# Delta-rule attention and MoE block: new values begin with a transpose, keys spread by ScalarE, another order of work

### Which function is being tuned?

```python
def step(carry, xs):                       # per chunk of C tokens
    W_t, W_avg = carry
    T = jnp.tril(Bi @ KiT, k=-1)
    inv = jnp.linalg.inv(eyeC + T)
    Ui = inv @ (Vi - Bi @ W_t)             # the new values
    W_new = W_t + KiT @ Ui
    ...
    O_i = Qi @ W_avg * a + Qi @ W_t * c + T_mat * (Qi @ KiT) @ Ui
...
o = o * jax.lax.rsqrt(jnp.mean(o * o, axis=-1, keepdims=True) + 1e-06) * rms_w
o = o.reshape(B, L, Dm)
return o @ Wout.T + bout
```

### What was edited?

The new values begin with a transpose of X in place of a product of X with minus the identity, so they have the other sign, and so have the state, its average and the outputs of the recurrence; the output weights are multiplied by -1 once at the start. Each half chunk's product with the state still adds to the same bank. `KT` and GpSimd's spread are gone: ScalarE copies the transposed keys with four copies of 32 partitions each straight into the diagonal blocks of `KTb`, whose rest is cleared once at the start. The order of all items is another one.

```diff
--- before.py
+++ after.py
@@ -93,38 +93,38 @@
 
 
 PLACES = dict(
-        solve=(141, 147, 155, 157, 158, 161, 167, 170, 173, 176, 177, 182, 186, 187, 188, 192, 195, 198, 199, 201,
-        203, 207, 208, 210, 215, 219, 220, 222, 224, 226),
-        usum=(236, 243, 287, 335),
-        S=(225, 252, 286, 336),
-        u1=(234, 254, 290, 338),
-        ffn=(394, 398, 402, 408, 416, 417, 422, 423, 425, 426, 433, 437, 440, 442, 443, 448, 450, 451, 452, 455, 459,
-        462, 464, 467, 468, 469, 473, 480, 483, 487, 493, 497, 499, 506, 512, 514, 517, 519, 524, 528, 531, 538, 539,
-        545, 548),
-        rep=(239, 261, 305, 341),
-        stage=(175, 191, 248, 327),
-        O=(245, 278, 318, 346),
-        osquare=(348,),
-        osum=(351,),
-        onorm=(356,),
-        w1=(238, 263, 296, 360),
-        oT=(363,),
-        xout=(367,),
-        ln1=(35,),
-        xn1=(39,),
-        carry=(42,),
-        keys=(212, 240, 260, 329),
-        prep=(46, 49, 51, 61, 70, 86, 104, 107, 127, 131, 137, 142, 148, 150, 152, 154),
-        ln2=(384,),
-        xn2=(388,),
-        Z=(247, 277, 307, 390),
-        u0=(229, 244, 272, 331),
-        conv=(63, 66, 75, 79),
-        w0=(232, 251, 282, 333),
-        inverse=(90,),
-        mix=(95,),
-        cross=(97, 98, 100, 101, 102, 112, 113, 122, 124, 126, 136, 143, 144, 145, 156),
-        route=(466,),
+        osum=(334,),
+        solve=(123, 128, 129, 137, 139, 140, 142, 146, 148, 152, 157, 160, 161, 165, 166, 168, 171, 173, 177, 178,
+        179, 183, 185, 187, 188, 189, 192, 193, 197, 199),
+        Z=(231, 244, 285, 336),
+        ffn=(379, 385, 390, 394, 397, 399, 402, 406, 409, 412, 414, 416, 425, 426, 428, 431, 434, 436, 438, 439, 442,
+        446, 447, 456, 458, 461, 466, 479, 481, 484, 487, 488, 489, 493, 504, 509, 510, 515, 524, 525, 528, 529, 532,
+        535, 536),
+        onorm=(339,),
+        w1=(211, 240, 283, 341),
+        oT=(347,),
+        xout=(349,),
+        ln1=(17,),
+        xn1=(19,),
+        carry=(29,),
+        prep=(33, 38, 43, 46, 53, 70, 85, 88, 103, 109, 115, 119, 121, 130, 133, 135),
+        u0=(203, 222, 260, 298),
+        ln2=(371,),
+        w0=(206, 229, 263, 308),
+        xn2=(374,),
+        S=(208, 233, 277, 318),
+        u1=(209, 236, 274, 316),
+        conv=(47, 54, 57, 61),
+        usum=(215, 219, 262, 310),
+        keys=(156, 216, 256, 284),
+        rep=(217, 246, 287, 325),
+        O=(225, 253, 301, 329),
+        stage=(144, 164, 226, 305),
+        mix=(67,),
+        cross=(71, 76, 81, 83, 84, 87, 90, 98, 99, 101, 106, 111, 125, 126, 136),
+        inverse=(74,),
+        route=(448,),
+        osquare=(330,),
 )
 
 def order():
@@ -243,7 +243,6 @@
         KX = sb("KX", 2, GB, 4, CT)
         QX = sb("QX", 2, GB, 4, CT)
         QZ = sb("QZ", 2, GB, CT)
-        KT = sb("KT", P)
         KTb = sb("KTb", 2, GB, P)
         Uh = sb("Uh", HALVES, P)
         UF = sb("UF", P)
@@ -306,8 +305,8 @@
         ffn_act, exp_done, std_ready, std2_ready, xT_high, x2T_high = (
             count(n, "act") for n in ("ffn_act", "exp_done", "std_ready", "std2_ready", "xT_high", "x2T_high"))
 
-        xb_ready, gram_done, q_staged, k_spread, u_summed, y_ready = (
-            count(n, "pool") for n in ("xb_ready", "gram_done", "q_staged", "k_spread", "u_summed", "y_ready"))
+        xb_ready, gram_done, q_staged, u_summed, y_ready = (
+            count(n, "pool") for n in ("xb_ready", "gram_done", "q_staged", "u_summed", "y_ready"))
 
         prep_ps, k_ps, u_ps, s_ps, w_ps, rep_ps, o_ps, z_ps, oT_ps, xo_ps, ffn_ps = (
             count(n, "pe") for n in ("prep_ps", "k_ps", "u_ps", "s_ps", "w_ps", "rep_ps", "o_ps", "z_ps",
@@ -459,8 +458,7 @@
                     pe.wait_ge(kt_sb, done(n.at(NJ, j)))
                 pe.wait_ge(w_sb, done(n.at(2 * NJ, c - 1)))
                 fresh = s == 0 and c == 0
-                mm = pe.matmul(ps_a[:, 0:P], X[:, v, 0, j, :], minus_ident, start=True, stop=fresh,
-                               skip_group_check=True)
+                mm = pe.transpose(ps_a[:, 0:P], X[:, v, 0, j, :], ident)
                 if not fresh:
                     for b in range(GB):
                         r = slice(CT * b, CT * (b + 1))
@@ -480,7 +478,7 @@
 
             def state(n, s, j, h):
                 pe.wait_ge(u_sb, done(n.at(2 * NJ, 2 * j + h)))
-                pe.wait_ge(k_spread, done(n.at(NJ, j)))
+                pe.wait_ge(kt_sb, done(n.at(NJ, j)))
                 if j == 0 and h == 0:
                     pe.wait_ge(w_sb, done(n.at(2 * NJ, -1)))
                 add_states(ps_w, j, Uh[:, h, :], s == 0 and j == 0 and h == 0).then_inc(w_ps, 1)
@@ -669,8 +667,11 @@
 
             def keys(n, j):
                 act.wait_ge(k_ps, done(n.at(NJ, j)))
-                act.wait_ge(k_spread, done(n.at(NJ, j - 1)))
-                act.copy(KT[:, :], ps_a[:, 0:P]).then_inc(kt_sb, 1)
+                act.wait_ge(z_ps, done(n.at(NJ, j - 2)))
+                for b in range(GB):
+                    r = slice(CT * b, CT * (b + 1))
+                    ins = act.copy(KTb[r, j % 2, b, :], ps_a[r, 0:P])
+                ins.then_inc(kt_sb, 1)
 
             def new_values(n, j, h):
 
@@ -774,6 +775,7 @@
             dve.memset(eps[:, 1:2], EPS_RMS)
             dve.memset(pre[:, :, :, :], 0.0)
             dve.memset(silu[:, 1, :], 0.0)
+            dve.memset(KTb[:, :, :, :], 0.0)
             dve.memset(score[:, :, :], -1.0)
             dve.memset(want[:, :, :], -1.0).then_inc(cleared, 1)
             dve.wait_ge(cleared, 1)
@@ -782,7 +784,7 @@
                 if part == 0:
                     dve.wait_ge(const_in, 16)
                     dve.wait_ge(weight_in, 32)
-                    dve.tensor_scalar(wout_s[:, :], wout, rmsw, None, ALU.mult).then_inc(ready, 1)
+                    dve.tensor_scalar(wout_s[:, :], wout, rmsw, -1.0, ALU.mult, ALU.mult).then_inc(ready, 1)
                 cols = SPLIT_COLS[part]
                 dve.wait_ge(w_high_in, part + 1)
                 dve.tensor_tensor(w_low[:, cols], whole[:, cols], w_high[:, cols], ALU.subtract).then_inc(weights_split, 1)
@@ -1094,12 +1096,6 @@
                     pool.tensor_tensor(QX[:, s, b], over(Qj[:, b], 1, 4), groupmask.rearrange("p (h t) -> p h t", t=CT), ALU.mult)
                 pool.tensor_tensor(QZ[:, s], Qj, over(neg_inv_tri[:, NJ * rs + j, :], 1, GB), ALU.mult).then_inc(q_staged, 1)
 
-            def spread(n, j):
-
-                pool.wait_ge(z_ps, done(n.at(NJ, j - 2)))
-                pool.wait_ge(kt_sb, done(n.at(NJ, j)))
-                pool.tensor_tensor(KTb[:, j % 2], over(KT[:, :], 1, GB), over(batchmask, 2, P), ALU.mult).then_inc(k_spread, 1)
-
             def usum(n, s, j):
 
                 pool.wait_ge(u_sb, done(n.at(2 * NJ, 2 * j + 1)))
@@ -1133,8 +1129,6 @@
                         cross(m, u, j)
                     elif kind == "stage":
                         stage(m, u, sm, j)
-                    elif kind == "keys":
-                        spread(m, j)
                     elif kind == "usum":
                         usum(m, sm, j)
                     elif kind == "ffn" and FFN[j][0] == "down" and FFN[j][1] % 3 == 2:
```

### Where does the old version spend its time?

One profiled execution on the slowest core, in us unless ns is written; L12 is line 12 of the kernel. 1 busy time (PEld: TensorE's weight loads), 2 busy tenths in 40 slices (PEclk: granted clock), 3 DMA queues, 4 the chain that ended last, 5 costly groups with the idle time before them and its releaser, 6 DMA issues.

```text
span 1580.5 us, 44148 instructions
## 1 busy us (share of the span) xinstructions
PE 1351.2 (85%) x16560; PEld 1026.4 (65%) x16560; DVE 1201.0 (76%) x2201; ACT 716.4 (45%) x1637; POOL 903.2 (57%) x1396
## 2 busy tenths in 40 slices
PE   2447698998979898998989899898989989898987
PEld 1134467676766767766676778567676767667776
DVE  4574879798797979779797978869797887977532
ACT  3122244555454554545445454535445454544354
POOL 0507457564656767455675746457575646567333
PEclk9997698999989999999989999899989999898989
DMA  3000000000000000000000000000000000000000
GB/s 144 0 8 1 1 2 9 7 2 15 2 15 2 15 2 2 15 4 15 2 15 2 2 16 2 15 4 15 2 6 11 2 15 2 8 2 8 2 8 7
DMA packets 5408, 16.26 MB, mean 10 GB/s; under 512 B 576, under 2 KB 576, under 8 KB 4800
## 3 DMA queue, kind: packets, MB, share of 16 engines
q1 hardware_dynamic: 5184, 13.28, 2.3%
HBM read 9.09 MB, written 4.19 MB: 8 GB/s over the span
## 4 chain that ended last, share of the span: by engine, by line
PE 63%; DVE 19%; issue 11%; ACT 4%; POOL 2%; DMA 1%; DVEq 0%; ACTq 0%; SPq 0%; POOLq 0%
PE ps_f L394 8%; PE ps_prep L433 8%; PE ps_f L395 7%; PE ps_f L396 7%; DVE X L887 6%; PE ps_b L450 4%; PE ps_b L492 4%; DVE tmp L885 3%; PE ps_f L564 3%; DVE cv L850 3%; PE ps_f L565 3%; PE ps_a L467 2%; PE ps_w L477 2%; PE ps_a L462 2%; PE ps_prep L394 2%
## 5 line engine op out<-in xcount | busy, mean ns | idle before, releaser
L994 DVE TENSOR_TENSOR hid<-silu,ps_f 128x512 f32<-128x512 f32 x240 | 163.7, 682 | 135.8 <-PE ps_f L396 106.2
L394 PE MATMUL ps_f<-x2T_high,w_low 128*128 128x512 f32 (+1 forms) x496 | 254.1, 512 | 3.6 <-issue 1.8
L1108 POOL TENSOR_TENSOR UF<-Uh 128x128 f32<-128x128 f32 x64 | 45.9, 718 | 333.9 <-ACT Uh L680 333.9
L885 DVE TENSOR_TENSOR tmp<-G,X 128x960 f32<-128x960 f32 (+14 forms) x240 | 216.6, 903 | 24.6 <-POOL G L1083 13.2
L887 DVE TENSOR_TENSOR X<-X,tmp 128x960 f32<-128x960 f32 (+14 forms) x240 | 219.5, 915 | 3.1
L727 ACT ACTIVATE wsum<-ps_f,mixw 128x128 f32<-128x128 f32 x576 | 163.9, 370 | 107.2 <-PE ps_f L565 86.4
L733 ACT ACTIVATE silu<-ps_f 128x512 f32<-128x512 f32 x240 | 142.8, 595 | 143.3 <-PE ps_f L396 99.9
L564 PE MATMUL ps_f<-w_all,hid 128*128 128x128 f32 x1024 | 202.4, 279 | 0.9 <-DVE hid L994 0.9
L565 PE MATMUL ps_f<-w_all,hid 128*128 128x128 f32 x1024 | 198.9, 276 | 0.0
L395 PE MATMUL ps_f<-x2T_low,w_high 128*128 128x512 f32 (+1 forms) x496 | 197.9, 399 | 0.0
L396 PE MATMUL ps_f<-x2T_high,w_high 128*128 128x512 f32 (+1 forms) x496 | 197.7, 399 | 0.0
(11 more groups left out here) (130 smaller groups left out, 2726.7 us busy)
## 6 DMA issues: line engine op xcount, KB each, us to landing
xin<-in_x SPq DMA_DIRECT2D x16, 256.0 KB, 2.7
out_y<-x SPq DMA_DIRECT2D x16, 256.0 KB, 2.1
hid<-in_split SPq DMA_DIRECT2D x1, 1925.0 KB, 12.8
w_all<-in_weights SPq DMA_DIRECT2D x1, 1352.5 KB, 8.6
c_all<-in_consts SPq DMA_DIRECT2D x1, 1243.0 KB, 5.6
hid<-in_split SPq DMA_DIRECT2D x1, 256.0 KB, 5.8
```

Source lines behind the costliest of these rows:

```text
L394: pe.matmul(o, lhs[1], rhs[0], start=True, stop=False)
L885: solve_chain.step(dve.tensor_tensor(tmp[:, :, :, 0:m], over(Ts, 1, 2), over(Xu[:, :, :, s], 3, m), ALU.mult))
L994: dve.tensor_tensor(hid[:, k, :], silu[:, k % 2, :], bank[:, :], ALU.mult).then_inc(ffn_dve, 1)
```

### How fast was the old version?

| | before |
|---|---|
| time, median of 3 | 1579.49 us (1579.17 to 1580.94) |
| profiled execution: time, span | 1582.61 us, 1580.5 us |
| PE busy | 1351.2 us (85%) |
| DVE busy | 1201.0 us (76%) |
| POOL busy | 903.2 us (57%) |
| ACT busy | 716.4 us (45%) |
| chain that ended last, by engine | PE 63%, DVE 19%, issue 11%, ACT 4%, POOL 2% |
| mean granted TensorE clock | 0.935 |

### What was expected?

The prediction took TensorE to set the pace mid-segment (63% of the chain of waits) and VectorE in other stretches (19%). It summed 1579.5 - 21 - 2 + 2 = 1558.5 us and predicted 1558 us, range 1532 to 1585.

### Faster or slower?

Faster: a run takes 5.8% less time than it did.

| | before | after |
|---|---|---|
| time, median | 1579.69 us (1579.17 to 1580.94) | 1487.93 us (1486.3 to 1489.45) |
| ratio | | 0.9418, 95% interval 0.9402 to 0.9434 |
| span of the profiled execution | 1580.5 us | 1486.5 us |
| PE busy, PE not busy | 1351.2, 229.3 us | 1300.6, 185.9 us |
| mean granted TensorE clock | 0.935 | 0.973 |

The kernel is 92 us faster, outside the range of 1532 to 1585 us. The spans differ by 94 us: TensorE is busy 51 us less and stands 43 us less. The clock has two levels, 1.2 and 2.4 GHz, so a mean of 0.935 over 1580.5 us is about 2 x 0.065 x 1580.5 = 205 us at the lower one, and 0.973 over 1486.5 us about 80 us. By the clock's records some 51 of the 205 and 38 of the 80 us lie in the first 190 us, the start-up.

The account below looks back on a forecast made before the run.

Parts of the forecast that it names:

- the new order is worth no more than 15 us either way, since solve, keys and FFN shift together: Order of all items: solve, keys and FFN roughly keep their distances, so no more than 15 us either way; largest unknown.
- GpSimd's spread gives little, since TensorE waited 1.3 us for KTb: GpSimd's queue: losing 64 spreads of 1.04 us and the hop from ScalarE gives perhaps 2 us.
- the transpose is one instruction of half the length of the pair, 28 us of work, 21 of them on the path: New values on TensorE: 0.22 us less in each of 128 products, 28 us of work, three quarters counted, 21 us.
- ScalarE's four copies cost 2 us net: Keys on ScalarE: four copies of about 0.27 us for one, 0.8 us more before kt_sb; 2 us taken back.
- The way to the other side: VectorE's solve against conv and FFN: TensorE stands 2.5 us longer in 16 segments, 40 us, ending at 1598 us; slower 0.12.

### Why was the prediction wrong?

It forecast 1558 us, by summing what each part of the change would be worth in the waits of the kernel before; measured were 1488 us. The direction was right, for reasons that the forecast gave no time to.

**The main cause is a pair.** The new order is worth 85 us only together with the keys' spread on ScalarE. Medians of the combinations that were run:

| code | old order | new order |
|---|---|---|
| as before | 1580 us | 1671 us |
| transpose only | 1568 us | not tried |
| spread by ScalarE only | 1590 us | 1494 us |
| both | 1573 us | 1488 us |

Neither order nor spread gains alone; together they take 1580 to 1494 us, 86 of the 92 us. The transpose adds the last 6. Not tried was the new order with the spread on GpSimd, but ahead of the work that blocks it there.

**Step "the new order is worth no more than 15 us either way, since solve, keys and FFN shift together".** This is the step that failed. With the new code the order was worth 85 us, with the old code it cost 90. Its reason fails in the diff itself. Solve moves 18 to 27 places earlier and the last FFN product only 12. So within a step of 167 places the last FFN product stood 12 places before the end of solve (47 and 59) and stands 3 behind it (35 and 32); the transposes of xn, the next step's normalized input, began 13 places before solve's end (46) and begin one behind it (33). The keys of the first chunk move by 56 places, those of the third by 4. What this changes is how VectorE's solve is dealt out against TensorE's FFN products. Before, TensorE stood once per step for xn and then for xT_low, the low part of the transposed input, and in that stretch the granted clock fell to 1.2 GHz (0.66 of 2.4 GHz over the 10 us around it); about 205 us ran at the lower clock in all, some 51 of them in start-up. After, solve ends before the next step's xT_low, TensorE still has FFN products and the first new values for that stretch, the wait for xT_low went from 42 to 1.4 us, and about 80 us ran at the lower clock, 38 of them in start-up. With the new code under either order the instructions are the same: TensorE stands 44 us less in the new one and is busy 39 us less. With only solve and the last FFN products put back into the old sequence, the new kernel took 1626 us, and the wait for the end of solve rose from 23 to 88 us: that interleaving is needed in the new order. But it isn't a piece that can be transplanted: in the old order the same interleaving made 1641 us of 1573, and the new sequence of the stretch around the transposes of xn made 1614, each time with new or longer waits, of about 30 to 100 us each, in place of the old one. What else of the new order is needed wasn't isolated.

**Step "GpSimd's spread gives little, since TensorE waited 1.3 us for KTb", the spread keys.** Right for the old order, where moving the spread alone cost 9 us, and wrong for the new one, where it was worth 177 us (1671 to 1494). A wait of 1.3 us is a property of the order. In the new order GpSimd has `mix` (which makes X) and six products of `cross` (the products from which solve's coefficients are summed) in its queue ahead of the spread of one chunk per step; with the old code TensorE stood for it 118 us in all, 15 times, up to 9.4 us. In one such step the spread's input was ready at 689.44 us, and the spread started at 698.6, just as the six products ended. The Trainium skill, "TensorE: Matmul & The Clock Gate", section "Architectural detail: the array is 16× 32×32, not 1× 128×128", says that each of GpSimd's cores works its queue strictly first in, first out; the trace of that kernel agrees. ScalarE has nothing of the kind in its queue at that point: in the new kernel the same chunk's copies were done at 711.8 us, while GpSimd was only beginning `mix`. That GpSimd is rid of 67 us of work is not the point: under the old order that relief gave no time.

**Step "the transpose is one instruction of half the length of the pair, 28 us of work, 21 of them on the path".** The mechanism is right and the size too large: the instructions took 38.5 us in place of 56.9, 18 us less, since the one is about as long as each of the two was (301 and 305 ns). Alone it gave 12.8 us; in the new order 6, for 17 us less busy TensorE (1317.5 to 1300.6), since the rest came back as waits.

**Step "ScalarE's four copies cost 2 us net".** The copies took 255 ns each, near the 270 forecast, 65.3 us in all. Under the old order TensorE waited 12.8 us for them before the matmuls of a chunk's first new values, and under the new order none of those matmuls waited for them. But with the spread moved alone TensorE's whole standing time was no longer than before (226.8 and 229.3 us), so why that kernel was 9 us slower isn't shown.

**The way to the other side** was that VectorE's solve might collide with the rest and cost 40 us. That mechanism is real, with the sign turned: it was the kernel before that paid for it, with up to 2.9 us in each of 16 steps, 42 us in all, for xT_low, which VectorE reached late among the items of solve.

### What carries over to other kernels?

Where every engine works off a static order, the worth of moving an operation to another engine can't be read from its waits under the old order: it is also a place in another queue, and it may be what allows an order that couldn't be used before. When a diff changes the order and the engine of an operation together, walk the queue of each engine in the new order past the dependent items, and ask what stands ahead of the operation. And a hole closed by moving its neighbours often reopens where the same slow chain is waited for next, so try an order as a whole.

### What did the runs show of the hardware?

VectorE's instructions with both inputs in SBUF get longer where they run beside GpSimd's, those with one in PSUM don't. X of 128x512 took 939 ns on average in the kernel before where GpSimd worked for over nine tenths of the instruction's time (13 of them), and 677 ns with the new interleaving in the old order where it worked for under a tenth (15); `hid` took 678 beside GpSimd and 684 without, in the kernel before. X of solve (both in SBUF) took 915 ns before, 881 with the spread moved alone, 883 with the order alone and 832 with both; `hid` of the experts (one input from PSUM) 682 before and 680 after. The Trainium skill, "SBUF — State Buffer", section "Who interferes with whom", says that a VectorE instruction with two SBUF inputs contends with a GpSimd instruction that reads SBUF, over a shared pair of ports that one of them holds at a time. These runs agree in which instructions change; how the two share the ports no run here shows. The two groups of solve before and after:

```profile
L887 DVE TENSOR_TENSOR X<-X,tmp 128x960 f32<-128x960 f32 (+14 forms) x240 | 219.5, 915 | 3.1
L885 DVE TENSOR_TENSOR tmp<-G,X 128x960 f32<-128x960 f32 (+14 forms) x240 | 216.6, 903 | 24.6 <-POOL G L1083 13.2 <-issue 4.9
```

```profile
L887 DVE TENSOR_TENSOR tmp<-G,X 128x960 f32<-128x960 f32 (+14 forms) x240 | 206.3, 860 | 20.0 <-POOL G L1085 13.2
L889 DVE TENSOR_TENSOR X<-X,tmp 128x960 f32<-128x960 f32 (+14 forms) x240 | 199.7, 832 | 4.2
```

Solve's instructions are 30 us shorter over the launch (436 to 406 us), without a change in their code. How much of the 92 us comes through this wasn't measured, but shorter ones don't by themselves give time: the spread moved alone shortened X by 8 us and gained none, and with the new interleaving in the old order they took 363 us, the least of all, in a kernel of 1641 us:

```profile
L887 DVE TENSOR_TENSOR tmp<-G,X 128x960 f32<-128x960 f32 (+14 forms) x240 | 182.0, 758 | 27.4 <-POOL G L1085 20.1
...
L889 DVE TENSOR_TENSOR X<-X,tmp 128x960 f32<-128x960 f32 (+14 forms) x240 | 180.7, 753 | 15.2 <-issue 10.1
```
